# Two graph-network layers in one kernel: fourth split buffer, first slab in four transfers, later softmax normalisation

**Profiler page.** One profiled execution on the slowest core, in us unless ns is written; L12 is line 12 of the kernel. 1 busy time (PEld: TensorE's weight loads), 2 busy tenths in 40 slices (PEclk: granted clock), 3 DMA queues, 4 the chain that ended last, 5 costly groups with the idle time before them and its releaser, 6 DMA issues.

```text
span 339.3 us, 4633 instructions
## 1 busy us (share of the span) xinstructions
PE 314.7 (93%) x1938; PEld 213.8 (63%) x1938; DVE 253.7 (75%) x338; ACT 146.3 (43%) x166; POOL 26.3 (8%) x26
## 2 busy tenths in 40 slices
PE   7899998999998989859997899999999999999996
PEld 6335434485845566537665698877776676878553
DVE  4445899958896888993779977778888887745683
ACT  1232003434362627752876428667666706320031
POOL 2340000000000000000000069000000002000000
PEclk9999999999999999996999699999999999999999
DMA  8999999998747688878876910248888883300001
GB/s 297 395 400 430 414 430 401 421 348 286 282 156 277 247 311 290 309 300 333 277 274 239 398 52 2 76 104 311 334 317 267 320 282 91 161 0 0 2 0 46
DMA packets 8196, 83.84 MB, mean 247 GB/s; under 512 B 1136, under 2 KB 1776, under 8 KB 3184
## 3 DMA queue, kind: packets, MB, share of 16 engines
q1 hardware_dynamic: 7424, 80.48, 62.9%
q10 hardware_dynamic: 608, 1.37, 1.7%
q0 software_dynamic: 144, 1.70, 1.2%
HBM read 83.15 MB, written 0.39 MB: 246 GB/s over the span
## 4 chain that ended last, share of the span: by engine, by line
PE 67%; DVE 15%; ACT 6%; DMA 5%; issue 5%; POOL 1%; DVEq 0%; POOLq 0%
PE bank L556 11%; PE bank L558 10%; PE bank L557 9%; PE bank L560 8%; PE bank L702 6%; DMA ends<-in_ends 4%; DVE part_lo L982 4%; DVE ends L1043 3%; PE bank L726 3%; PE bank L895 3%; ACT part_hi L428 3%; PE bank L567 3%; PE bank L790 2%; ACT U L275 2%; PE bank L869 2%
## 5 line engine op out<-in xcount | busy, mean ns | idle before, releaser
L982 DVE TENSOR_TENSOR part_lo<-ring,part_hi 128x1024 fp32r<-128x1024 f32 x91 | 111.9, 1247 | 38.3 <-ACT part_hi L428 36.7
L428 ACT CAST part_hi<-ring 128x1024 fp32r<-128x1024 f32 x91 | 94.4, 1048 | 96.1 <-PE bank L558 71.2
L556 PE MATMUL bank<-part_hi,xT_hi 128*96 128x512 f32 x96 | 41.2, 429 | 8.0 <-DVE part_lo L982 6.3
L558 PE MATMUL bank<-part_hi,xT_lo 128*96 128x512 f32 x96 | 38.3, 399 | 0.0
L557 PE MATMUL bank<-part_lo,xT_hi 128*96 128x512 f32 x96 | 38.2, 398 | 0.0
L560 PE MATMUL bank<-ring,fm 128*96 128x512 f32 x84 | 37.8, 592 | 0.0
L560 PE MATMUL bank<-ring,xT 128*96 128x512 f32 x64 | 28.5, 593 | 2.2 <-DMA ring<-in_stream 2.2
L556 PEld LDWEIGHTS bank<-part_hi,xT_hi 128*96 128x96 f32 x96 | 15.8, 164 | 18.0 <-DVE part_lo L982 7.4
L560 PEld LDWEIGHTS bank<-ring,fm 128*96 128x96 f32 x84 | 13.4, 163 | 17.9 <-issue 17.0
L567 PE MATMUL bank<-ident 128*128 128x128 f32 x160 | 21.3, 293 | 1.6 <-POOL ident L357 1.6
L567 PEld LDWEIGHTS bank<-ident 128*128 128x128 f32 x160 | 20.6, 207 | 3.2 <-POOL ident L357 1.6
(11 more groups left out here) (187 smaller groups left out, 458.9 us busy)
## 6 DMA issues: line engine op xcount, KB each, us to landing
ring<-in_stream SPq DMA_DIRECT2D x32, 2048.0 KB, 8.5
early<-in_coef SPq DMA_DIRECT2D x4, 992.0 KB, 8.8
ends<-in_ends POOLq DMA_DIRECT2D x1, 1664.0 KB, 14.2
by_node<-in_ends ACTq DMA_DIRECT2D x1, 1248.0 KB, 7.3
up_low<-in_coef SPq DMA_DIRECT2D x1, 1024.0 KB, 13.6
up_high<-in_coef SPq DMA_DIRECT2D x1, 1024.0 KB, 12.7
dn_low<-in_coef SPq DMA_DIRECT2D x1, 1024.0 KB, 9.0
dn_high<-in_coef SPq DMA_DIRECT2D x1, 1024.0 KB, 8.5
```

The lines of the kernel that those rows point to most:

```text
L428: nc.scalar.copy(part_hi[:, n % NSPLIT, :], ring[:, slot_of(i), c * PART:(c + 1) * PART]).then_inc(hi_ready, 1)
L556: nc.tensor.matmul(b, lhs[1][:, tile, :], hi[:, cols], start=start, stop=False)
L558: mm = nc.tensor.matmul(b, lhs[2][:, tile, :], hi[:, cols], start=False, stop=stop)
L982: nc.vector.tensor_tensor(part_lo[:, n % NSPLIT, :], ring[:, slot_of(i), c * PART:(c + 1) * PART], part_hi[:, n % NSPLIT, :].bitcast(F32), ...
```

**Old kernel.**

| what | value |
|---|---|
| time, median of 3 runs | 340.39 us (339.78 to 340.49) |
| the profiled execution | 341.07 us, span 339.3 us |
| PE, DVE, ACT busy over the span | 314.7, 253.7, 146.3 us |

**Computes.**

```python
x = x + gnn0(layernorm(x))     # q,k,v and iq,ik,iv projections, masked softmax, 16 heads, wo
x = x + ffn0(layernorm(x))     # h = x@W_exp + b; h = gelu(butterfly(h) + ub); h = butterfly(h); h@W_con + b_con + down_bias
# gnn1, on n = rms_norm(layernorm(x)) @ W_down
xl, xr = n @ Wl, n @ Wr
msg = xl[src] + xr[dst]
e = einsum('ehd,hd->eh', where(msg > 0, msg, 0.2 * msg), att)
p = exp(e - segment_max(e, dst)[dst])
denom = segment_sum(p, dst)
alpha = p / (denom[dst] + 1e-16)
x = x + segment_sum(alpha[..., None] * xl[src], dst).reshape(n, 256) @ W_up
# ffn1
x = x + layernorm(x) @ weight.T + pooled @ disha
```

**Change tried.** The first slab comes in four transfers with a semaphore each, so that its first part can be used before the rest has landed. There are four split buffers; to make room, the tile `bias2` goes and its rows come through `bcs` later. In the expansion VectorE and ScalarE run three parts of the next slab ahead where they ran two, and the first mix stands one slab later. In the pair softmax the exponentials are transposed at once and multiplied by the transposed counts; their sums come from a matmul with ones (`den_done`), and the aggregated values are divided instead of the weights. The last layer's first slab has all four parts split where it had three, and ten fillers stand where twenty did.

```diff
-NSPLIT = 3
+NSPLIT = 4
...
-    return 3 if slab == STREAM else PARTS
+    return PARTS
...
-            for i in range(SLOTS):
+            for c in range(PARTS):
+                cols = slice(c * PART, (c + 1) * PART)
+                sp.dma_start(ring[:, 0, cols], A["stream"][0][:, cols]).then_inc(first_in[c], 16)
+            for i in range(1, SLOTS):
                 load(i)
...
                     coef(3)
+                    sp.wait_ge(con_biased, 1)
+                    sp.dma_start(bcs[:], A["rows"][2:3, :].broadcast_to([T, D])).then_inc(bias_in, 16)
...
             for n in range(EXP_SLABS):
                 split_until(GNN_SLABS + n, PARTS)
-                if n >= 4 and n % 2 == 0:
-                    evac_up1((n - 4) // 2)
-                split_until(GNN_SLABS + n + 1, 2)
+                if n >= 5 and n % 2:
+                    evac_up1((n - 5) // 2)
+                split_until(GNN_SLABS + n + 1, 3)
...
-                if n >= 3 and n % 2:
-                    up1((n - 3) // 2)
+                if n >= 4 and n % 2 == 0:
+                    up1((n - 4) // 2)
+            up1(2)
             exp_turn(7)
             up1(3)
...
-                sub_until(GNN_SLABS + min(n + 2, EXP_SLABS), 2)
+                sub_until(GNN_SLABS + min(n + 2, EXP_SLABS), 3)
...
+            nc.tensor.transpose(bank[5][0:T, 0:T], count[:], ident[0:T, 0:T]).then_inc(count_turned, 1)
...
-            keep_clock(20, 7)
-            pe.wait_ge(alpha_ready, 1)
+            keep_clock(10, 7)
+            pe.wait_ge(pair_exp, 1)
...
+            by_head(3, lambda h: ones[:]).then_inc(den_done, 1)
+            by_head(5, lambda h: tok[:, 1, h * 64:(h + 1) * 64]).then_inc(agg_done, 1)
...
-            sub_until(STREAM, 3)
+            sub_until(STREAM, 4)
...
-            dve.wait_ge(pair_exp, 1)
-            step(nc.vector.tensor_tensor(pr, pr, count[:, None, :].broadcast_to([T, H1, T]), ALU.mult))
-            step(nc.vector.tensor_reduce(den[:, 0:H1], pr, AX.X, ALU.add))
-            step(nc.vector.tensor_scalar(den[:, 0:H1], den[:, 0:H1], 1e-16, None, ALU.add))
-            step(nc.vector.reciprocal(den[:, 0:H1], den[:, 0:H1]))
-            nc.vector.tensor_tensor(pr, pr, den[:, 0:H1, None].broadcast_to([T, H1, T]), ALU.mult).then_inc(alpha_ready, 1)
             dve.wait_ge(alpha_turned, 1)
-            nc.vector.tensor_copy(alpha[:, H1:2 * H1, :], bank[4][0:T, 0:H1 * T].rearrange("p (h t) -> p h t", t=T)
-                                  ).then_inc(alphaT_ready, 1)
+            nc.vector.tensor_tensor(alpha[:, H1:2 * H1, :], bank[4][0:T, 0:H1 * T].rearrange("p (h t) -> p h t", t=T),
+                                    countT[:, None, :].broadcast_to([T, H1, T]), ALU.mult).then_inc(alphaT_ready, 1)
+            dve.wait_ge(den_done, 1)
+            whole = sfm[2][:, 2:4, :]
+            step(nc.vector.tensor_scalar(whole, bank[3][:, 0:2 * T].rearrange("p (k t) -> p k t", t=T),
+                                         1e-16, None, ALU.add))
+            step(nc.vector.reciprocal(whole, whole))
             dve.wait_ge(agg_done, 1)
-            nc.vector.tensor_copy(sfm[2][:, 0:2, :], bank[5][:, 0:2 * T].rearrange("p (k t) -> p k t", t=T)
-                                  ).then_inc(agg_ready, 1)
+            nc.vector.tensor_tensor(sfm[2][:, 0:2, :], bank[5][:, 0:2 * T].rearrange("p (k t) -> p k t", t=T), whole,
+                                    ALU.mult).then_inc(agg_ready, 1)
```

More of the change, by code:

```diff
@@ L174, in program @@
             ("probs_by_source", [T, HEADS, T], F32))
-        *_, B0, B1, U, bias2 = phase(
+        *_, B0, B1, U = phase(
             *mixes("_2"),
@@ L179, in program @@
             ("B1", [P, NT, T], F32),
-            ("U", [P, HID], F32),
-            ("bias2", [T, D], F32))
+            ("U", [P, HID], F32))
         V, by_node = phase(
@@ L190, in program @@
         z_lo = z_lo[:, 0:NT * T].rearrange("p (n t) -> p n t", t=T)
-        hot_by_node, _, edge_rhs, lr_hi, lr_lo, alpha, small_fm, msg = phase(
+        hot_by_node, _, edge_rhs, lr_hi, lr_lo, alpha, small_fm, msg, countT, ones = phase(
             ("hot_by_node", [P, 2, NT * GRP], F32R),
@@ L199, in program @@
             ("small_fm", [P, 3, KD * T], F32),
-            ("msg", [P, 2, EL], F32))
+            ("msg", [P, 2, EL], F32),
+            ("countT", [T, T], F32),
+            ("ones", [T, 64], F32))
         bank = [ctx.enter_context(nc.psum_tensor(f"bank{i}", [P, BANK], F32)) for i in range(8)]
@@ L220, in program @@
         slab_in = [sem(f"slab_in{i}") for i in range(SLOTS)]
+        first_in = [sem(f"first_in{c}") for c in range(PARTS)]
         down_in, up_in = sem("down_in"), sem("up_in")
@@ L261, in program @@
         rhs_ready = sem("rhs_ready")
-        pair_done, pair_shift, pair_exp, alpha_ready = (
-            sem("pair_done"), sem("pair_shift"), sem("pair_exp"), sem("alpha_ready"))
+        count_turned = sem("count_turned")
+        pair_done, pair_shift, pair_exp, den_done = (
+            sem("pair_done"), sem("pair_shift"), sem("pair_exp"), sem("den_done"))
         alpha_turned, alphaT_ready = sem("alpha_turned"), sem("alphaT_ready")
@@ L271, in program, with loads @@
         block = ctx.enter_context(nc.Block())
+        def loads(i):
+            return 16 * (i // SLOTS + (slot_of(i) > 0))
         def take_step(to, m, pair, x, copy):
@@ L325, in _ @@
                     sp.dma_start(bcs[:], A["rows"][1:2, :].broadcast_to([T, D])).then_inc(bias_in, 16)
-                    sp.dma_start(bias2[:], A["rows"][2:3, :].broadcast_to([T, D])).then_inc(bias_in, 16)
                 if i == 20:
@@ L387, in _ @@
                     pool.wait_ge(dn_high_grown, s)
-            pool.wait_ge(bias_in, 32)
             pool.wait_ge(centered, 4)
-            nc.gpsimd.tensor_tensor(x[:], x[:], bcs[:], ALU.add).then_inc(pool_step, 1)
-            pool.wait_ge(pool_step, 4)
-            nc.gpsimd.tensor_tensor(x[:], x[:], bias2[:], ALU.add).then_inc(con_biased, 1)
+            for n in range(2):
+                pool.wait_ge(bias_in, 16 * (n + 1))
+                nc.gpsimd.tensor_tensor(x[:], x[:], bcs[:], ALU.add).then_inc(con_biased, 1)
             root(3)
@@ L423, in split_until @@
                     if c == 0:
-                        act.wait_ge(slab_in[slot_of(i)], 16 * (i // SLOTS + 1))
+                        act.wait_ge(slab_in[slot_of(i)], loads(i))
                     if n >= NSPLIT:
@@ L546, in part @@
                 else:
-                    pe.wait_ge(slab_in[slot_of(i)], 16 * (i // SLOTS + 1))
+                    if i == 0:
+                        pe.wait_ge(first_in[c], 16)
+                    else:
+                        pe.wait_ge(slab_in[slot_of(i)], loads(i))
                     raw = ring[:, slot_of(i), c * PART:(c + 1) * PART]
@@ L918, in _, with by_head @@
             pe.wait_ge(alphaT_ready, 1)
[L919 to L923, removed]
+            def by_head(b, rows):
+                for h in range(H1):
+                    p0 = 64 * (h % 2)
+                    mm = nc.tensor.matmul(bank[b][p0:p0 + 64, (h // 2) * T:(h // 2 + 1) * T],
+                                          rows(h), alpha[:, H1 + h, :], start=True, stop=True)
+                return mm
+            by_head(3, lambda h: ones[:]).then_inc(den_done, 1)
+            by_head(5, lambda h: tok[:, 1, h * 64:(h + 1) * 64]).then_inc(agg_done, 1)
             keep_clock(3, 7)
@@ L1237, in _ @@
                 if n == 0:
-                    dve.wait_ge(con_biased, 1)
+                    dve.wait_ge(con_biased, 2)
                     dve.wait_ge(con_half, 1)
@@ L1263, in _ @@
                                   ).then_inc(wd_fm, 1)
+            dve.wait_ge(count_turned, 1)
+            nc.vector.tensor_copy(countT[:], bank[5][0:T, 0:T])
+            nc.vector.memset(ones[:], 1.0)
             sub_until(STREAM, 2)
```

**Outcome.** Change in run time: -3.2%.

The changed kernel took 328.37 us (median of 4 runs, 328.09 to 332.25; one more took 330.22) against 340.44 us of the kernel before (median of 4 runs); the ratio is 0.9678, 95% interval 0.9614 to 0.9743. The forecast was 328.4 us. The profile is of the execution of 332.25 us, the slowest of the four, with a span of 330.5 us.

What follows compares the result with a forecast made beforehand. VectorE, at about 6.5 us a slab, was to bound the expansion; 9 + 2 + 1.4 + 0.3 = 12.7, taken as 12 off 340.4, gave 328.4 us. No range was given; the strongest rival said 341.5 us.

Steps and rivals of the forecast that it cites:

- Three parts run ahead: Expansion: a fourth buffer lets three parts of the next slab wait ready while VectorE adds a bias and composes weights.
- this step: Expansion, 123 to 195 us: a fourth buffer and later first mix save 9 us, including the first clock loss.
- the bound that it named: Expansion: VectorE, busy 57.4 of 72 us, becomes the bound at about 6.5 us a slab; at most some 14 go.
- The rival that it named: Expansion slabs and coefficients come late, the expansion gains nothing, pauses cost the clock again: 341.5 us; no chance given.
- Its price of composing: Expansion: composing weights takes VectorE 1.2 us of its about 6.5 us a slab.
- the first slow stretch: Expansion, first mix: the later first mix avoids this clock loss; a mix takes 2.83 us against 1.50.
- the second, near 190 us: Expansion: this clock loss stays, since its wait for an evacuation stays.
- the step that this loss stays whole: Expansion: the clock loss near 190 us was to remain, so the 9 us included only the first clock loss.
- The end of the contraction: Contraction's last part waits for the reused buffer from 269.96 to 272.32; the fourth buffer saves about 2 us.
- The softmax: Pair softmax: 2.2 us of VectorE work leave the path, about 0.8 comes back, 1.4 gained.
- The last layer gave 0.33 us: Last layer's first slab: splitting the last raw part gives 0.3 us (1.72 against 1.39).
- The first slab in four transfers: Kernel start: the earlier first slab gives nothing; third slab and edge list land as before, TensorE released at 54 us.

**Why the prediction was right, and where its terms were off.**

**The main cause is the expansion, and in it two edits that need each other.** The forecast was 328.4 us, and 328.37 was measured. The stage of the eight expansion slabs with the four first-step mixes went from 69.35 to 57.23 us, 12.1 us, where the median time fell by 12.1 in all; what the other stages gave and lost nearly cancels. The two edits are a fourth pair of split buffers, so that ScalarE and VectorE can work further ahead of TensorE, and the first mix (32 matmuls on the composed butterfly weights) placed one slab later, when its weights are ready. Kernels with the one edit, the other, both and none separate them. Those with three buffers also run two parts ahead instead of three and leave one part of the last layer's first slab unsplit; all else is as in the changed kernel:

| | first mix early | first mix late |
|---|---|---|
| three split buffers | 340.44 us, ratio 0.9983, stage 68.77 us | 336.24 us, ratio 0.9895, stage 64.43 us |
| four split buffers | 336.48 us, ratio 0.9890, stage 65.23 us | 330.08 and 328.37 us, ratios 0.9712 and 0.9678, stage 58.10 and 57.23 us |

The ratio is to the kernel before, run beside each. Each edit alone takes 3 to 4 us off the time, both together 9 to 12. In the stage it is 4.3 and 3.5 us alone and 10.7 to 11.5 together, so each is worth about 3 us more with the other than without. With three buffers a slab stalls on the ring of ScalarE, VectorE and TensorE: ScalarE waited 20.5 us for buffers even with the late mix, and 10.5 us with four (6.3 to 6.4 us of each began before the stage). With the early mix and four buffers, the mix waits for weights that VectorE is still composing (3.7 us). It then runs at the slow clock (2.68 us for 32 matmuls instead of 1.50), ScalarE stands 5.1 us waiting for its result, and VectorE up to 5.7 us for ScalarE. The fourth buffer makes TensorE reach the mix earlier, so without the move it runs into a longer wait there (3.7 us against 2.9), and part of what the buffer gives is lost. Three parts run ahead, which the prediction named as the use of the fourth buffer, are the smaller part of its worth: with four buffers, the late mix and only two parts ahead the stage already took 59.58 us, and the time could not be told from that of the changed kernel (ratio 0.9701).

**The direction and the mechanism of this step were right, its size was not.** The prediction took 9 us for the expansion, from a VectorE that has about 6.5 us of work a slab and becomes the bound; the stage gave 11.3 to 12.1 us. VectorE was busy 28.98 of the first 30 us, as forecast, but from 155 to 167 us TensorE was the engine without idle time (12.00 of 12 us, VectorE 10.29). Over the stage VectorE's idle time went from 14.0 to 2.9 us, so the bound that it named, some 14 us at most, was nearly reached. The rival that it named, slabs and coefficients that come late when the stage shortens, cost the stage nothing to speak of: over it the core received 354 GB/s, 299 before, and ScalarE waited once, 0.6 us, for a slab. Its price of composing was low, 1.2 us a slab where 1.6 were measured.

**The clock.** The prediction let the first slow stretch (granted clock 0.75 from 153 to 165 us) go with the later mix and the second, near 190 us, stay with its wait for an evacuation, ScalarE's copy of a mix's result out of its bank. The first went in every kernel with the late mix: that mix took 1.50 us, 2.83 before. In the second the wait stayed (1.64 us before, 1.63 after), but its cost did not: the last of the four mixes, right behind the wait, took 2.82 us before, and 1.59 and 2.44 us in the two profiles of the changed kernel, where the clock fell only behind it or after it had begun. So the step that this loss stays whole was wrong, and 0.4 to 1.2 us of what the stage gave beyond 9 is this. A mix of 32 matmuls takes 2.83 us at the lower of the two levels and 1.50 at the higher. The Trainium skill, "TensorE: Matmul & The Clock Gate", section "What's actually happening", says that the array's clock has two states, 1.2 and 2.4 GHz, set by how busy TensorE has been; the ratio of those two times (1.9) agrees.

**The end of the contraction was misread.** The prediction took 2 us there, since the chain of waits went over a split (1.06 us) and its subtraction (1.24 us) from 269.96 to 272.32 us. But TensorE worked on other parts meanwhile; its own idle time before that last part was 0.32 us, in the brackets of its timeline:

```profile
272.32 0.47 PE L805 MATMUL bank<-part_hi,z_hi 128*96 128x512 f32 x1 [0.32 <-DVE part_lo L982]
```

The stage from the last mix to the end of the contraction gave 0.74 us in all. A chain shows what released the last instruction, not how long its engine stood idle.

**The softmax gave 0.8 us, not 1.4.** From the end of the exponential to the products with W_up it took 4.81 us before and 4.02 after. The five operations of VectorE, 2.2 us, went, as forecast. Back came 1.4 us, where the prediction had put eight small matmuls, an add and a reciprocal at 0.8 in all, a half of it hidden. The term that was missized is the reciprocal: on 4 sums a partition it took 0.17 us, on the 192 values a partition of the new place 1.36, all of it on the path, beside 0.37 for an addition of that shape. The Trainium skill, "VectorE: DVE Perf Modes", section "First, the fixed hardware budget", says that the reciprocal is an iterative divide with a repeat count of 8. The trace agrees in kind: it is 3.7 times as long as the addition beside it.

**The last layer gave 0.33 us, as forecast, but one more part is now split ahead of an urgent operation.** ScalarE splits all four parts of the last layer's first slab before the small operation lr_hi that the edge stage waits for. The prediction had no such term. Five profiles have kernels that do so: the changed kernel twice, and with two parts run ahead, with the early mix, and with the first slab in one transfer. They differ in when that slab landed:

| kernel | landed after its issue | TensorE idle before the edge stage's first 16 matmuls | these 16 took | that execution |
|---|---|---|---|---|
| changed, second profile | 9.67 us | 0.21 us | 4.24 us | 328.90 us |
| two parts run ahead | 10.31 us | 0.84 us | 4.24 us | 331.87 us |
| changed, first profile | 11.23 us | 1.76 us | 5.86 us | 332.25 us |
| early first mix | 11.56 us | 2.09 us | 5.86 us | 341.12 us |
| first slab in one transfer | 12.02 us | 2.55 us | 7.11 us | 340.45 us |

The first of these matmuls in the last two rows, and the chain of the last (start us, us, what):

```profile
285.05 0.70 PE L883 MATMUL bank<-hot_by_node,lr_hi 96*128 96x512 f32 x2 [2.09 <-ACT lr_hi L531]
```
```profile
276.57 0.88 PE L884 MATMUL bank<-hot_by_node,lr_hi 96*128 96x512 f32 x2 [2.55 <-ACT lr_hi L531]
```
```profile
259.91 12.02 DMA ring<-in_stream
...
276.57 7.11 PE bank L884 x16
```

Of the 3.35 us between the two profiles of the changed kernel, 1.55 us are this idle time and 1.62 us the slow clock behind it. In the last row the granted clock was still 0.58 from 283 to 300 us. The order is not new: the kernel before splits three parts (2.94 us) ahead of lr_hi, and its slab landed 8.98 us after its issue, in time. The fourth split takes ScalarE 0.95 us more, but with four buffers the load is also issued earlier, 3.0 us before the end of the contraction instead of 2.2. Counted from the issue, the latest harmless landing is therefore nearly the same (an estimate: the product that lr_hi reads ended 12.6 us after the issue before and 13.5 after; less 2.9 and 3.9 us of splits, this leaves 9.7 and 9.6), and what differs is that the slab landed later, 9.67 to 12.02 us in these five profiles and 8.98 to 9.68 in the three of kernels with three splits. Why it lands later, and whether a kernel with lr_hi first would lose the spread of 328 to 332 us, was not tried.

**The first slab in four transfers does not come out at nothing at its place.** The prediction said that the third slab and the edge list land when they did. TensorE started at 8.54 instead of 9.90 us, but the third slab (slab 2) landed at 21.2 to 21.9 us instead of 20.4, in six traces against two. The last operand ahead of the expansion was ready 1.73 us later than before in the changed kernel's first profile, 1.39 in its second, and still 1.23 later with the first slab in one transfer again, in a profile with a clock loss of its own near 10 us. So the later landing is shown; how much of the 1.4 to 1.7 us is its doing is not. Between 1 and 10 us the core received 271 to 286 GB/s with four transfers and 332 to 346 with one. In the time no loss is shown: with one transfer the ratio was 0.9673 [0.9613, 0.9734], with four 0.9712 [0.9666, 0.9758]. Whether the size of the transfers or the order of the first bytes slows them was not tried.

So the total came out to 0.03 us because the misses cancelled, and that closeness is luck: the expansion gave 2 to 3 us more than its term, and the contraction's end, the softmax and the start gave 3 to 4 us less. The changed kernel once more took 330.08 us.

**What to carry to other kernels.**

When three engines pass buffers round, count the work of the busiest one per round and put nothing into another engine's order that waits for it: a buffer more and a later place for the one operation that waits for weights were worth 3 to 4 us each and 9 to 12 together. Read a gain at the end of a chain from the idle time of the engine that ends last, not from the pieces of the chain: 2.4 us of the chain stood for 0.32 us of idle time here. Before a sum is moved to where it is wider, look up what a reciprocal costs at that width, and before work is put ahead of a small urgent operation, ask what happens when its transfer lands late.

**What the runs showed of the hardware that I had not expected.**

A reciprocal of 128x192 f32 took 1.36 us where an addition of the same shape took 0.37, and one of 96x4 took 0.17. Fetching 2 MB as four transfers of 512 KB at the start of the kernel brought TensorE's first matmul forward by 1.4 us, yet the core received 271 to 286 GB/s from 1 to 10 us instead of 332 to 346. The same slab of 2 MB took 9.67 and 11.23 us from issue to landing in two executions of the same kernel, and up to 12.02 us in a near copy of it. After 1.6 us of idle time TensorE kept its full clock through the next mix of 32 matmuls in one execution (1.59 us) and lost it during that mix in another of the same kernel (2.44 us).
